# Output projection from high and low parts of context and weights, bias added to the base outputs

### Which function is being tuned?

```python
x = L0_attn_x
xn = _layernorm(x)
# attention
ctx = jnp.einsum('bkgql,bkle->bkgqe', probs, v)
ctx = ctx.reshape(B, 16, L, 64).transpose(0, 2, 1, 3).reshape(B, L, 1024)
attn = ctx @ W_out + b_out          # (2, 1024, 1024) @ (1024, 256)
# experts
base_y = _silu_mul(xn @ base_gate_up) @ base_down
ffn = base_y + sum(comb[:, e] * (_silu_mul(xn @ expert_gate_up[e]) @ expert_down[e]) for e in range(8))
return x + attn + ffn
```

### What does the change do?

The output weights and each context tile are divided into a high part (rounded to fp32r) and a low part (the rest, as fp32r). VectorE makes both parts of the weights, in the last two units of attention. For each tile ScalarE makes the high part of the context and VectorE the low part, each one tile ahead of the products, in two buffers. TensorE then takes three fp32r products (high x high, high x low, low x high) for each of the 8 float32 ones. The bias is no longer added per output tile but where the base outputs leave PSUM, where a copy becomes an add.

```diff
--- before.py
+++ after.py
@@ -102,7 +102,7 @@
         row_out = big[:, 0:NT * (NHK + NKV) * ST].rearrange("p (t h c) -> p t h c", t=NT, c=ST)
 
 
-        mid = sb("mid", [P, 4608])
+        mid, mid_r = sb_both("mid", [P, 4608])
         xs = mid[:, 0:NT * D].rearrange("p (t d) -> p t d", d=D)
         q_nat = mid[:, 0:4 * QT * P].rearrange("p (r t c) -> p r t c", r=4, t=QT)
         k_nat = mid[:, 2048:2048 + TB * 2 * ST].rearrange("p (t c) -> p t c", t=TB)
@@ -134,6 +134,10 @@
         y_sb = wrk[:, 4096:4608].rearrange("p (r c) -> p r c", r=2)
 
         wo = wrk[:, 0:8 * D].rearrange("p (c d) -> p c d", c=8)
+        wo_hi = mid_r[:, 0:8 * D].rearrange("p (c d) -> p c d", c=8)
+        wo_lo = mid_r[:, 8 * D:16 * D].rearrange("p (c d) -> p c d", c=8)
+        ct_hi = [KT4[:, 0, h, :].rearrange("p (c q) -> p c q", c=8) for h in range(2)]
+        ct_lo = [QTs[:, 2 * h:2 * h + 2, :].rearrange("p a (c q) -> p (a c) q", q=P) for h in range(2)]
         fx = wrk[:, 2048:2048 + 4 * D].rearrange("p (r d) -> p r d", r=4)
         fy = wrk[:, 3072:3072 + 4 * D].rearrange("p (r d) -> p r d", r=4)
         fb = sb("fb", [P, 2, D])
@@ -218,6 +222,7 @@
         t_rx = sem("t_rden_in_quarters")
         t_cst = [sem(f"t_ctx_stored{i}") for i in range(2)]
         o_w = sem("o_w_in")
+        o_wh, o_wl, o_hi, o_lo = sem("o_w_high"), sem("o_w_low"), sem("o_ctx_high"), sem("o_ctx_low")
         o_in = [sem(f"o_tile_in{i}") for i in range(4)]
         o_ct = [sem(f"o_ctx_in{i}") for i in range(NT)]
         o_y = [sem(f"o_rows_picked{i}") for i in range(4)]
@@ -682,6 +687,15 @@
                     act.wait_ge(t_nrm, u - 1)
                 nc.scalar.activation(ctx_raw[:, u % 2, :], ps_ctx, ACT.Copy).then_inc(t_cev, 1)
 
+            def high_ctx(t):
+
+                act.wait_ge(o_ct[t], 16)
+                if t == 1:
+                    act.wait_ge(t_s, 8 * UNITS)
+                if t >= 2:
+                    act.wait_ge(o_mm, t - 1)
+                nc.scalar.activation(ct_hi[t % 2], ct[t], ACT.Copy).then_inc(o_hi, 1)
+
             def act_gap(n, gap):
                 item, _ = gaps.get((n, gap), ((0, 0), None))
                 if isinstance(item[1], str):
@@ -714,10 +728,14 @@
                             ev_misc(lu, name)
                     if kt in (5, 6) and lu:
                         quarters(lu - 1, kt - 5)
+                    if lu == UNITS - 1 and kt == 2:
+                        high_ctx(0)
 
             ctx_out(UNITS - 1)
             ov = out.rearrange("b (t p) d -> (b t) p d", p=P)
             for t in range(NT):
+                if t + 1 < NT:
+                    high_ctx(t + 1)
                 if t == LATE:
                     for e in range(2):
                         quarters(UNITS - 1, e)
@@ -811,7 +829,12 @@
             def ev_y(n, h):
                 dve.wait_ge(f_y, n + 1)
                 base_tile = n < NT
-                V.tensor_copy(y_base[:, n % YR, :] if base_tile else y_sb[:, h, :], ps_y).then_inc(f_ye, 1)
+                if base_tile:
+                    if n == 0:
+                        dve.wait_ge(s_bias, 16)
+                    V.tensor_tensor(y_base[:, n % YR, :], ps_y, bias[:, :], ALU.add).then_inc(f_ye, 1)
+                else:
+                    V.tensor_copy(y_sb[:, h, :], ps_y).then_inc(f_ye, 1)
 
 
             steps = [0]
@@ -1029,11 +1052,34 @@
                 dve.wait_ge(o_in[r], 32 * (t // 4 + 1))
                 dve.wait_ge(o_y[t % 4], 32 * (t // 4 + 1))
                 olink(V.tensor_tensor(fx[:, r, :], fx[:, r, :], fy[:, r, :], ALU.add))
-                olink(V.tensor_tensor(fx[:, r, :], fx[:, r, :], bias[:, :], ALU.add))
                 olink(V.scalar_tensor_tensor(fx[:, r, :], y_pick[:, t, 0, :], wts[:, 2, t:t + 1], fx[:, r, :], ALU.mult, ALU.add))
                 olink(V.scalar_tensor_tensor(fx[:, r, :], y_pick[:, t, 1, :], wts[:, 3, t:t + 1], fx[:, r, :], ALU.mult, ALU.add))
 
+            def low_w(half):
+
+                part = slice(4 * half, 4 * half + 4)
+                dve.wait_ge(o_wh, 1)
+                V.tensor_tensor(wo_lo[:, part, :], wo[:, part, :], wo_hi[:, part, :].bitcast(F32), ALU.subtract).then_inc(o_wl, 1)
+
+            def low_ctx(t):
+
+                dve.wait_ge(o_hi, t + 1)
+                if t == 0:
+                    dve.wait_ge(t_s, 8 * (UNITS - 2))
+                if t == 1:
+                    dve.wait_ge(t_s, 8 * UNITS)
+                if t >= 2:
+                    dve.wait_ge(o_mm, t - 1)
+                V.tensor_tensor(ct_lo[t % 2], ct[t], ct_hi[t % 2].bitcast(F32), ALU.subtract).then_inc(o_lo, 1)
+
             for lu in range(UNITS):
+                if lu == UNITS - 2:
+                    dve.wait_ge(o_w, 16)
+                    dve.wait_ge(t_misc, misc_index(UNITS - 4, "T1") + 1)
+                    dve.wait_ge(t_pv, 8 * (UNITS - 4))
+                    V.tensor_copy(wo_hi, wo).then_inc(o_wh, 1)
+                if lu == UNITS - 1:
+                    low_w(1)
                 for kt in range(8):
                     if lu + 2 < UNITS:
                         reduce(lu + 2, kt)
@@ -1045,9 +1091,14 @@
                     negmax(lu + 2)
                 if lu:
                     normalise(lu - 1)
-
-            dve.wait_ge(s_bias, 16)
+                if lu == UNITS - 2:
+                    low_w(0)
+                if lu == UNITS - 1:
+                    low_ctx(0)
+
             for t in range(NT):
+                if t + 1 < NT:
+                    low_ctx(t + 1)
                 if t == LATE:
                     invert(UNITS - 1)
                 rows_sum(t)
@@ -1311,17 +1362,19 @@
                         misc(lu, name)
             weighted(UNITS - 1, 7)
 
-            pe.wait_ge(o_w, 16)
+            pe.wait_ge(o_wl, 2)
             for t in range(NT):
                 if t == LATE:
                     misc(UNITS, "DEN")
-                pe.wait_ge(o_ct[t], 16)
+                pe.wait_ge(o_lo, t + 1)
                 if t == 0:
                     pe.wait_ge(t_red, 16 * UNITS)
                 if t >= 4:
                     pe.wait_ge(o_done, t - 3)
                 for c in range(PAIRS):
-                    last = mm(bank[t % 4][:, 0:D], ct[t][:, c, :], wo[:, c, :], start=c == 0, stop=c == PAIRS - 1)
+                    c_hi, c_lo = ct_hi[t % 2][:, c, :], ct_lo[t % 2][:, c, :]
+                    for j, (a, b) in enumerate([(c_hi, wo_hi), (c_hi, wo_lo), (c_lo, wo_hi)]):
+                        last = mm(bank[t % 4][:, 0:D], a, b[:, c, :], start=c == 0 and j == 0, stop=c == PAIRS - 1 and j == 2)
                 last.then_inc(o_mm, 1)
     return nc
```

### Where does the old version spend its time?

One profiled execution on the slowest core, in us unless ns is written; L12 is line 12 of the kernel. 1 busy time (PEld: TensorE's weight loads), 2 busy tenths in 40 slices (PEclk: granted clock), 3 DMA queues, 4 the chain that ended last, 5 costly groups with the idle time before them and its releaser, 6 DMA issues.

```text
span 917.5 us, 14560 instructions
## 1 busy us (share of the span) xinstructions
PE 874.5 (95%) x4822; PEld 476.0 (52%) x4822; DVE 624.2 (68%) x969; ACT 442.5 (48%) x726; POOL 627.5 (68%) x368
## 2 busy tenths in 40 slices
PE   4979998999999999999999999999999999999998
PEld 3667787888888867333333333333333333332587
DVE  4787664545545586677777777777877777872675
ACT  2742332223223322666666666666666666667200
POOL 5930579445440000799999999999999999999600
PEclk9999999999999999999999999999999999999999
DMA  9998332223731110322121212211432423101572
GB/s 337 319 283 317 114 127 81 73 95 124 192 122 52 54 45 24 93 59 65 35 76 47 62 50 65 59 56 44 122 93 67 112 79 86 47 20 35 144 222 77
DMA packets 128936, 95.73 MB, mean 104 GB/s; under 512 B 33184, under 2 KB 119456, under 8 KB 128864
## 3 DMA queue, kind: packets, MB, share of 16 engines
q1 hardware_dynamic: 120480, 75.84, 27.8%
q0 software_dynamic: 4736, 14.68, 4.9%
q10 hardware_dynamic: 3648, 4.27, 1.3%
HBM read 55.05 MB, written 39.71 MB: 103 GB/s over the span
## 4 chain that ended last, share of the span: by engine, by line
PE 37%; POOL 33%; issue 19%; DVE 3%; ACT 1%; DMA 0%; POOLq 0%; SPq 0%; ACTq 0%; DVEq 0%
POOL big L548 15%; POOL big L553 14%; PE ps_f L1128 9%; PE ps_f L1149 9%; PE ps_s L1128 3%; POOL xd L510 3%; PE ps_f L1324 3%; PE ps_s L1324 3%; PE ps_cm L1273 3%; PE ps_f L1135 2%; PE ps_s L1261 1%; PE ps_s L1110 1%; PE ps_cm L1240 1%; ACT big L708 1%; PE ps_f L1252 1%
## 5 line engine op out<-in xcount | busy, mean ns | idle before, releaser
L953 DVE TENSOR_REDUCE mpart<-ps_f 128x2 f32<-128x1024 f32 x240 | 288.2, 1211 | 109.3 <-PE ps_f L1252 103.2
L708 ACT ACTIVATE big<-ps_s 128x1024 f32<-128x1024 f32 x256 | 261.7, 1022 | 123.0 <-PE ps_s L1261 106.3
L548 POOL TENSOR_TENSOR big<-big 128x1024 f32<-128x1024 f32 x128 | 298.8, 2365 | 0.5
L1273 PE MATMUL ps_cm<-big,mid 128*64 128x512 f32 x1024 | 276.2, 617 | 4.1 <-ACT r_eq L683 0.4
L553 POOL TENSOR_TENSOR big<-big 128x1024 f32<-128x1024 f32 x64 | 150.9, 2361 | 106.6 <-ACT big L708 106.4
L1261 PEld LDWEIGHTS ps_s<-QT_r,KT_r 64*128 64x128 f32 x512 | 47.6, 183 | 169.5 <-ACT big L708 149.4
L1261 PE MATMUL ps_s<-QT_r,KT_r 64*128 64x512 f32 x512 | 127.6, 495 | 2.1 <-ACT big L708 0.9
L1273 PEld LDWEIGHTS ps_cm<-big,mid 128*64 128x64 f32 x1024 | 51.5, 134 | 97.5 <-issue 96.5
L1252 PE MATMUL ps_f<-KT_r,QT_r 64*128 64x512 f32 x480 | 95.1, 393 | 0.0
L1128 PE MATMUL ps_f<-big_r,xT_hi 128*128 x232 | 76.6, 411 | 0.0
L1149 PE MATMUL ps_f<-big_r,wrk_r 128*128 x312 | 61.1, 294 | 6.7 <-issue 2.3
(11 more groups left out here) (160 smaller groups left out, 1276.4 us busy)
## 6 DMA issues: line engine op xcount, KB each, us to landing
qd<-big SPq DMA_DIRECT2D x16, 512.0 KB, 4.1
mid<-qd SPq DMA_DIRECT2D x32, 256.0 KB, 3.0
cd<-big SPq DMA_DIRECT2D x32, 256.0 KB, 2.1
big<-cd SPq DMA_DIRECT2D x14, 512.0 KB, 5.5
r_gt<-xd SPq DMA_DIRECT2D x39, 128.0 KB, 2.0
yd<-wrk SPq DMA_DIRECT2D x39, 128.0 KB, 1.7
big<-L_ffn_expert_gate_up SPq DMA_DIRECT2D x4, 1024.0 KB, 9.8
big<-L_ffn_expert_gate_up POOLq DMA_DIRECT2D x4, 1024.0 KB, 6.0
```

The lines of the kernel that those rows point to most:

```text
L548: nc.gpsimd.tensor_tensor(o, o, probs[:, kt, :, :], ALU.add).then_inc(t_add, 1)
L708: nc.scalar.activation(probs[:, kt, :, :], ps_s[:, :].rearrange("p (h q) -> p h q", h=2), ACT.Exp, scale=SCALE).then_inc(t_e, 1)
L953: V.tensor_reduce(mpart[:, v % 2, 4 * qt:4 * qt + 4].rearrange("p (e k) -> p e k", k=2)[:, :, kc], ps_f[kc][:, :].rearrange("p (e k) -> p ...
L1273: last = mm(ps_ctx[e * DV:(e + 1) * DV, :], v_nat[:, lu // 4 % 2, kt, :], probs[:, kt, e, :], start=kt == 0, stop=kt == 7)
```

### How long did it take before?

| what | value |
|---|---|
| time, median of 3 | 919.1 us (918.92 to 919.38) |
| profiled execution: time, span | 919.26 us, 917.5 us |
| granted TensorE clock, mean | 0.998 of full speed |
| busy: PE, DVE, ACT, POOL | 874.5, 624.2, 442.5, 627.5 us |
| output stage: first product, end of the last final add | 858.09, 915.26 us |
| bias add L1032, mean | 425 ns |
| issue of one output store on ScalarE (L725), tile 1 | 0.35 us |
| GpSimd's gathers L559 of the last two units, start | 839.11 and 854.22 us |

### What happened to the run time?

The edit cost 2.6% of the run time.

| | before | after |
|---|---|---|
| time, median | 919.24 us | 943.19 us (942.93 to 944.77) |
| ratio | 1 | 1.0257 (1.0244 to 1.027) |
| span of the profiled execution | 917.5 us | 941.4 us |
| first output product starts | 858.09 us | 862.84 us |
| final add of tile 0 starts | 866.30 us | 869.68 us |

Up to the last two units of attention the two traces agree: the last maxima's transpose starts at 829.37 before and 829.42 after. Of the 23.9 us of the span, 3.4 are there when tile 0's final add starts, and 20.6 come between tile 0's and tile 15's. (Before, the first turns were shorter than the steady 3.45 us: TensorE had products ready while tile 0 waited, and the final adds of tiles 1, 3, 4 and 5 followed 2.3 to 2.6 us after the one ahead of them.)

A forecast was written before the change was run, and what follows sets the result against it. The prediction took the output stage to hang on a ring of ScalarE and VectorE work, about 4.55 us a tile, instead of TensorE's products. 919.1 + 13 (stage) + 9 (later first product) = 941 us, range 930 to 950.

The forecast's parts named there:

- TensorE saves about 10 us of work: Output stage: 24 products of a tile take about 2.84 us instead of 3.5, some 10 us less over 16 tiles.
- The ring of about 4.55 us: Output stage: store issue, high part, low part, row sums and final add wait in turn, 4.55 us a tile against 3.45.
- The stage, predicted at about 70 us (+13): Output stage: some 13 ring turns plus tile 2's inversion, transpose and normalisation lengthen it from 57 to about 70 us.
- The slip of the first product: End of attention: splits waiting for GpSimd's adds delay VectorE's inversions and the first product by 3 to 12 us, taken as 9.
- the sum of 941 us: Whole kernel: 919.1 + 13 for the stage + 9 for the slip; slower, chance 0.95.
- The bias "for nothing": Base outputs: the bias adds replace copies of equal length, so they cost nothing.
- The way to the other side: Output stage: the ring overlaps more, TensorE's 2.84 us sets the pace, splits find free slots: 909 us; chance of faster 0.03.

### Why was the prediction right?

**The cause.** The kernel became slower, 919.2 to 943.2 us (ratio 1.0257, 1.0244 to 1.027), because each output tile now waits for a ring through two engines: final add on VectorE, store issue and high part on ScalarE, low part and row sums on VectorE, next final add. It takes 4.65 us a tile where float32 products had taken 3.45, and 20.6 of the 24 us come between the final adds of tiles 0 and 15; the other 3.4 are there at tile 0's. With ScalarE's high part put ahead of the wait for the final add and of the store, and nothing else changed, the kernel took 920.45 us.

**TensorE saves about 10 us of work.** It was predicted that 24 products take about 2.84 us a tile instead of 3.5, but that this doesn't set the time. At the full clock they start 0.12 us apart, 2.88 us for 24, against a steady 3.45 us before (6.91 for two tiles): 9 us over 16 tiles. That nothing of it counts was shown by leaving out the 16 products of a tile that have a low part in them: 944.03 us in one run, the same pace of 4.65 us.

**The ring of about 4.55 us.** It was added up from a store issue of 0.35, a high part of 1.02, a low part of 1.22, row sums of 1.5 and a final add of 0.42. Measured were 0.37, 1.07, 1.23, about 1.5 and 0.43, and 4.64 to 4.65 for the turn with its handovers. Adding one operation of 0.45 us to the ring, the bias, made the pace 5.10 us.

**The stage, predicted at about 70 us (+13), took 76.4 us (+19).** It counts from the first product to the end of the last final add, 57.2 us before. This term was too small. Thirteen turns of the ring took 60.4 us, the turn around tile 2, with its inversion, transpose and normalisation in line, 6.9, the last turn, which has no split in it, 1.9 and the last final add 0.4. The rest is tile 0: its final add began 6.8 us after the first product, as the low part of tile 1 came first (ScalarE had its high part ready only at 864.5), and then the first row sum waited for GpSimd's last add until 868.6. The prediction has no term for that wait; had the final add followed tile 0's 2.84 us of products, it would have come 4 us earlier. Another 1.3 us are the ring's 0.1 us a turn. The last 1 us is in the sum: thirteen turns of 4.55 us with the other pieces give about 71 us without any wait at tile 0, and thirteen times the 1.1 us between 4.55 and 3.45 are already 14.3, more than the 13 that were put in.

**The slip of the first product, predicted as 3 to 12 us and taken as 9, was 4.75 us.** The mechanism was right: splits with two SBUF inputs wait for GpSimd's adds. The prediction counted the weights' high part among them, which is a copy with one SBUF input; none of its rows showed that, and the trace bears it out. This copy took 9.64 us and the weights' two subtractions 12.77 us; read from PSUM, beside the same adds, the subtractions took 2.36 us together, tile 0's final add came 3.6 us earlier (counted from attention's last maxima), and 4.0 us of the time were gone (940.55 us). With most of GpSimd's last adds left out the subtractions took 2.36 us as well, from SBUF. The size was off because VectorE got in more easily than taken: both subtractions ended one behind the other in a single pause, and the first context tile's split got in between two adds (1.28 us). And the slip of the first product is not what reached the time: tile 0's products had ended by 866.6 us, and its first row sum waited until 868.6. What the splits cost at tile 0, 3.4 us at its final add, came the other way round: they held up GpSimd's gathers and adds by 3.6 us, so its last add ended 3.8 us later, at 868.3, and the first row sum could end only then.

The Trainium skill, "SBUF — State Buffer", section "SBUF: two separate sides", says that VectorE and GpSimd share one pair of ports as an exclusive lock, which the one that starts first keeps for its whole instruction: a GpSimd operation, or a VectorE operation that runs in a mode with two ports or has two SBUF inputs, the latter only against a GpSimd operation that reads SBUF. The traces agree (a row sum of 0.42 us took 2.62 beside an add, and an add of 2.35 us took 3.37 beside a split), and show in addition that a waiting VectorE operation need not get the next turn: the weights' first subtraction, issued at 844.36 us, sat out GpSimd's adds until 854.9, more than four of 2.35 us, while two context splits, issued within 0.4 us of the end of an add, got in right behind it. That only a late one gets in isn't the rule either: with most of GpSimd's last adds left out, the weights' copy was issued at 830.91 us and got in at 834.8, between a full-sized add and a small one. What decides this stays open.

The two misses, 6 us too little in the stage and 4 too much ahead of it, nearly cancel, so it is by luck that the sum of 941 us is closer to 943.2 than its terms are.

**The bias "for nothing".** This step missed in its reach. The adds at the base outputs cost nothing visible, but what was taken out of the row sums counts in the ring: with the bias added per tile again the stretch from tile 0 to tile 15 took 7.5 us more. In the sum it had been used, as the row sums were counted without the bias.

**The way to the other side** (the ring overlaps more, 909 us) didn't come. Even with ScalarE's high part ahead of the store and the splits read from PSUM the kernel took 916.07 us, ratio 0.996 (0.9944 to 0.9976): VectorE's own five operations need 2.97 us a tile.

### What carries over to other kernels?

When operands have to be prepared per tile by another engine, follow the preparation back through each engine's program order: one wait for a finished tile, standing ahead of the preparation in an in-order engine, joins all of them in a ring, and its length is the sum of all parts, however idle each engine looks. Put the preparation two tiles ahead, before any wait for a result. Before counting a saving on the busiest engine, add up the new work of the next one: here 3.45 us of products became 2.88, but VectorE's work of a tile came to 2.97, and the best of the kernels here took 916.07 us, a ratio of 0.996. And keep operations of VectorE with two SBUF inputs, and its copies from SBUF to SBUF, out of stretches where GpSimd works without pauses, above all ahead of something that a third engine waits for; here reading the operand from PSUM took the wait away even with a copy more.

### What had not been expected

TensorE's clock fell where TensorE had waited. In the kernel after it was busy for 1.85 of the 4 us from 856 to 860, as ScalarE waited for the inversion; then (columns: window, length, busy us and count on PE, PEld, DVE, ACT, POOL, granted clock, DMA share, GB/s):

```profile
856.00:860.00 4.00, 1.85 (x10) 0.58 (x10) 1.95 (x4) 1.95 (x6) 3.98 (x3) 1.00 0.15 39
860.00:862.00 2.00, 1.89 (x8) 0.20 (x4) 1.75 (x3) 0.92 (x1) 2.00 (x2) 0.80 0.00 0
862.00:864.50 2.50, 2.45 (x10) 1.70 (x9) 0.73 (x1) 1.65 (x2) 2.50 (x1) 0.50 0.28 107
864.50:869.50 5.00, 5.00 (x42) 4.90 (x41) 4.89 (x4) 0.00 (x1) 3.82 (x2) 0.99 1.03 283
```

0.50 is 1.2 GHz, 1.00 is 2.4. The last products with the values took 1.83 us (1.08 before) and the first ones of tile 0 ran at the lower level too, which is 0.75 us of the first product's 4.75; but tile 0's final add was waiting for the row sum behind GpSimd, so it had no part in the time. In the stage itself it fell once more (0.64 from 884.0 to 888.8 us, after TensorE had been busy for 3.25 of the 8 us from 876 to 884), and the turns stayed at 4.65 us. With two thirds of the products left out the stage ran at 0.50 from 880 to 930 us; TensorE then took 2.08 us for 8 products and still waited 2.57 us a tile. This ring of other engines hid even the halved clock.

VectorE's splits held up GpSimd as well: the gather took 1.76 and 1.77 us in the two pauses in which they ran, and 0.96 or 0.97 in the other kernels' last units where none ran beside it; an add beside a split took 3.37 us instead of 2.35.
